# Cross attention and expert layer on one core: stacked products of rounded halves, and a mask added by matmul

## The chip, the cores and the metric

The kernel runs on one core of a Trainium2 chip. The metric is the device time in microseconds (us). Five engines matter: PE (TensorE, matmuls), DVE (VectorE), ACT (ScalarE), POOL (GpSimd) and SP (SyncE, which issues DMAs). ACT and POOL can issue DMAs too.

## The reference

```python
# x, ctx: (8, 256, 128) f32; 8 heads of 16
q = _layernorm(x); k = v = ctx
ig, fg = gates(concat([q, k, v]))                      # (8, heads, 256)
F = cumsum(log_sigmoid(fg))
log_D = where(tril, F[:, :, :, None] - F[:, :, None, :] + ig[:, :, None, :], -inf)
D = exp(log_D - max(log_D, -1))
C = einsum('bhsd,bhtd->bhst', qh, kh) / sqrt(16) * D
h = einsum('bhst,bhtd->bhsd', C / (normalizer(C) + 1e-6), vh)
x = x + head_norm(h) * norm_w
x = x + ffn(_layernorm(x))    # 2 shared experts and the top 4 of 16 routed ones, width 64, gelu
```

## The kernel before

The 8 batches of 256 tokens are worked in 4 pairs (`i`). Attention has 16 units (`u`): unit u is four heads (`q` = 0 or 1) of batch u // 2, so a pair has four units. Batches have two tiles of 128 tokens; within a tile the attention is computed exactly, and what earlier tokens of the batch give comes by a state matrix (`make_state`), so all four-head blocks that are masked are 128 x 128 on the diagonal.

Each engine runs a loop over slots `v` with an order written out by hand; engines meet at semaphores. In slot v PE does `exponents(v + 1)` (logs of the decay D in PSUM tile `pE`, from rounded high and low parts `Gst`, `Mst`), at some slots `turn_queries`, `gates` and `turn_heads`, then `heads(v - 1)` (C times values), `products(v + 1)` (queries times keys, PSUM tile `pQK`), and at every fourth slot `turn_rows`. ACT exponentiates `pE` into D (`decay`), copies queries out of PSUM (`take_queries`, to `qT`) and heads (`take_heads`). POOL sets the elements of D above the diagonal to zero (`causal`) and signals `D_ready`; VectorE multiplies C = pQK x D (`weigh`), makes the gate rows of the next pair at each third slot of a pair (`gate_rows`, with a running maximum `Mrow`), and normalizes heads. POOL also adds the finished heads to x (`finish`), copies values (`values`), and takes the low halves of weights and activations.

Keys have their heads in two copies, even and odd, with zeros between (`keys`, 32 rows for two heads), which 32 small DMAs load at the start. A product has 32 rows of keys and queries in full precision; one such instruction is two rows of the profile.

After unit 15 come 36 chunks of the expert layer (`up`, `gelu`, `weigh_experts`, `down`).

## Time and profile before

| | us |
|---|---|
| time, median of 3 runs (lowest, highest) | 166.95 (166.94, 168.11) |
| the profiled execution: time, span | 166.88, 165.2 |
| PE, DVE, ACT, POOL busy | 146.9, 112.1, 108.2, 103.0 |
| attention, first product of pair 1 to pair 2 to pair 3 | 34.24 to 52.82 to 72.16 |

The span is what the profile covers, and 1.7 us of the time lie around it. Busy time is counted by instructions; a busy PE is not one at its peak. Idle time of an engine costs only where another waits for it.

### The profile page before, as it was taken

How to read it: one execution, taken by the hardware profiler on the slowest of the kernel's cores; microseconds unless marked ns; L12 is line 12 of the kernel's file. 1: busy time of each engine (PE TensorE's matmuls, PEld its weight loads, DVE VectorE, ACT ScalarE, POOL GpSimd, SP SyncE). 2: the span in 40 equal slices, each digit the busy share in tenths (PEclk: the TensorE clock that was granted, in tenths of full speed). 3: DMA queues.
4: the chain of work that ended last, by engine and by line, in shares of the span. 5: the costliest groups of instructions: out<-in, count | busy, mean ns of one | idle time of the engine just before them, and what ended most of it. 6: DMA issues, size and time to landing. Idle time of an engine off the chain costs nothing.

```text
span 165.2 us, 3468 instructions
## 1 busy us (share of the span) xinstructions
PE 146.9 (89%) x1145; PEld 106.6 (65%) x1145; DVE 112.1 (68%) x334; ACT 108.2 (65%) x228; POOL 103.0 (62%) x106
## 2 busy tenths in 40 slices
PE   6778789899998899999969969969959999999991
PEld 2244577677767677677747646557847888887830
DVE  2569278988899979797799988632289354553701
ACT  3263828495767778796654587287988887877801
POOL 8706662222560908749999298659756897987910
PEclk9999999999999999999999999999999999999999
DMA  5978990000000000000000000000000993994202
GB/s 152 288 195 274 275 250 12 0 6 0 4 0 0 4 0 0 4 2 0 4 2 4 2 0 0 2 0 0 4 0 20 248 223 92 235 228 119 63 1 64
DMA packets 10864, 11.47 MB, mean 69 GB/s; under 512 B 1200, under 2 KB 7360, under 8 KB 10848
## 3 DMA queue, kind: packets, MB, share of 16 engines
q1 hardware_dynamic: 10608, 10.69, 25.3%
q10 hardware_dynamic: 240, 0.57, 1.2%
q8 instruction: 9, 0.15, 0.4%
q14 instruction: 7, 0.06, 0.1%
HBM read 10.14 MB, written 1.11 MB: 68 GB/s over the span
## 4 chain that ended last, share of the span: by engine, by line
PE 48%; DVE 24%; POOL 8%; issue 7%; ACT 5%; DMA 4%; ACTq 1%; DVEq 0%; POOLq 0%
PE pQK L889 4%; DMA spread<-consts 4%; DVE C L1211 3%; PE pE L1005 3%; PE pE L1006 2%; PE pE L866 2%; PE pE L1007 2%; PE pT L1033 2%; PE pT L1035 2%; PE pT L1034 2%; PE pH L1033 2%; DVE Mrow L1169 2%; DVE vw L1202 2%; PE pH L1035 2%; PE pH L1034 2%
## 5 line engine op out<-in xcount | busy, mean ns | idle before, releaser
L449 POOL TENSOR_SCALAR_AFFINE_SELECT D<-D 128x1024 f32<-128x1024 f32 x16 | 18.1, 1129 | 26.7 <-ACT D L619 26.7
L1211 DVE TENSOR_TENSOR C<-pQK,D 128x1024 f32<-128x1024 f32 x16 | 19.4, 1213 | 6.2 <-POOL D L449 3.8
L706 ACT ACTIVATE sel<-spares 128x512 fp32r<-128x512 f32 x29 | 18.2, 627 | 4.3 <-PE pH L1035 2.4
L619 ACT ACTIVATE D<-pE 128x1024 f32<-128x1024 f32 x16 | 16.3, 1016 | 6.8 <-PE pE L870 6.7
L889 PE MATMUL pQK<-qT,keys 32*128 32x128 f32 x256 | 18.6, 282 | 1.3 <-DVE C L1211 0.7
L1348 DVE TENSOR_TENSOR spares<-pQK,spares 128x512 f32<-128x512 f32 x16 | 10.9, 684 | 12.2 <-ACT spares L696 8.0
L889 PEld LDWEIGHTS pQK<-qT,keys 32*128 32x128 f32 x256 | 15.7, 186 | 4.9 <-issue 4.9
L504 POOL TENSOR_TENSOR Mst<-spares,sel 128x512 fp32r<-128x512 f32 x10 | 13.0, 1305 | 5.7 <-ACT sel L706 5.7
L504 POOL TENSOR_TENSOR Gst<-spares,sel 128x512 fp32r<-128x512 f32 x10 | 12.9, 1294 | 3.1 <-ACT sel L706 2.8
L866 PE MATMUL pE<-sel,Gst 128*128 128x256 f32 x64 | 11.8, 306 | 2.7 <-DVE Gst L1173 2.1
L866 PEld LDWEIGHTS pE<-sel,Gst 128*128 128x128 f32 x64 | 8.6, 188 | 5.2 <-DVE Gst L1173 3.6
L504 POOL TENSOR_TENSOR sel<-spares,sel 128x512 fp32r<-128x512 f32 x9 | 11.6, 1293 | 0.1
L626 ACT ACTIVATE hT<-pH 128x256 f32<-128x256 f32 x16 | 6.1, 378 | 7.7 <-PE pH L924 7.7
L1005 PE MATMUL pE<-x2hi,up_hi 128*128 128x512 f32 x24 | 10.7, 445 | 0.0
L870 PE MATMUL pE<-Mst,sel 128*128 128x256 f32 x64 | 10.3, 282 | 0.0
L650 ACT ACTIVATE x2hat<-x_sb,shift,rstd 128x128 f32<-128x128 f32 x16 | 6.8, 484 | 4.6 <-DVE shift L1279 4.6
L1348 DVE TENSOR_TENSOR spares<-pQK,keys 128x512 f32<-128x512 f32 x8 | 5.5, 690 | 6.0 <-ACT pQK L696 6.0
L1007 PE MATMUL pE<-x2hi,up_lo 128*128 128x512 f32 x24 | 9.5, 394 | 0.0
L1006 PE MATMUL pE<-x2lo,up_hi 128*128 128x512 f32 x24 | 9.5, 394 | 0.0
L870 PEld LDWEIGHTS pE<-Mst,sel 128*128 128x128 f32 x64 | 8.7, 188 | 0.0
L493 POOL TENSOR_TENSOR x2lo<-x2T,x2hi 128x512 fp32r<-128x512 f32 x4 | 5.1, 1276 | 4.8 <-ACT x2hi L662 4.8
L921 PE MATMUL pH<-qdec,state 128*128 128x128 f32 x32 | 7.8, 326 | 0.0
(201 smaller groups left out, 397.3 us busy)
## 6 DMA issues: line engine op xcount, KB each, us to landing
keys<-gate_rows_hbm SPq DMA_DIRECT2D x8, 256.0 KB, 5.5
x_sb<-x SPq DMA_DIRECT2D x4, 256.0 KB, 5.1
ctxT<-ctx_cols SPq DMA_DIRECT2D x4, 256.0 KB, 4.9
ctx_sb<-ctx_rows SPq DMA_DIRECT2D x4, 256.0 KB, 5.3
keys<-ctx_cols SPq DMA_DIRECT2D x32, 32.0 KB, 3.7
D<-gate_rows_hbm SPq DMA_DIRECT2D x4, 256.0 KB, 4.3
C<-gate_rows_hbm SPq DMA_DIRECT2D x4, 256.0 KB, 7.1
out<-spares SPq DMA_DIRECT2D x3, 256.0 KB, 5.8
```

The costliest lines, as they stand in the source:

```text
L449: nc.gpsimd.affine_select(out=d, in_=d, pattern=[[0, UHEADS * TILES], [1, P]], compare_op=ALU.is_ge, fill=0.0, base=0, channel_multiplier= ...
L504: nc.gpsimd.tensor_tensor(gact_lo[n % 3], gact[n % 4], gact_hi[n % 3].bitcast(F32), ALU.subtract).then_inc(gact_lo_ready, 1)
L619: nc.scalar.activation(D[:, u % 2, :, :, :].rearrange("p h k s -> p (h k s)"), pE[:, :, :, :].rearrange("p h k s -> p (h k s)"), ACT.Exp). ...
L706: nc.scalar.activation(gact_hi[n % 3], gact[n % 4], ACT.Copy).then_inc(gact_hi_ready, 1)
L866: nc.tensor.matmul(pE[:, 2 * half:2 * half + 2, k, :], Gst[:, i % 2, k * P:(k + 1) * P], sel[:, r:r + 2, :], start=(k == 0), stop=False, s ...
L870: last = nc.tensor.matmul(pE[:, j, :, :], sel[:, bb * HEADS + q * UHEADS + j, :], Mst[:, i % 2, :], start=False, stop=True, skip_group_che ...
L889: last = nc.tensor.matmul(pQK[:, 2 * group + e, k, :], keys[rows, e, a + k * P:a + (k + 1) * P], qT[rows, i % 2, t:t + P], start=True, sto ...
L1005: nc.tensor.matmul(up_bank(n), up_hi[:, w], x2hi[:, t], start=True, stop=False)
L1006: nc.tensor.matmul(up_bank(n), up_hi[:, w], x2lo[:, t], start=False, stop=False)
L1007: nc.tensor.matmul(up_bank(n), up_lo[:, w], x2hi[:, t], start=False, stop=True).then_inc(up_in_psum, 1)
L1211: nc.vector.tensor_tensor(C[:, u % 2, :, :, :].rearrange(flat), pQK[:, :, :, :].rearrange(flat), D[:, u % 2, :, :, :].rearrange(flat), ALU ...
L1348: nc.vector.tensor_tensor(gact[n % 4], spread_bank(n), other, ALU.mult).then_inc(gact_ready, 1)
```

## The change

Two things are exchanged. First, `causal` on POOL goes. A matrix `later_r` with -1e30 for the later tokens is made once, and each unit's exponents get two matmuls of it with the identity, 512 columns each, into the same PSUM tile; `weigh` now waits for `exp_done`. Second, the products of pairs 1 to 3 (pair 0 keeps the old ones) are taken of rounded halves: queries and keys are split into a high half (by ACT: `high_queries`, `high_keys`) and a low half (by POOL: `low_queries`, `low_keys`). SP writes each half twice to HBM (`write_queries`, `write_keys`), and POOL reads them back by DMA as stacks (`stack_queries`, `stack_keys`): for a head 64 rows, with the four combinations of halves under each other, and two heads in the 128 rows, the queries with zeros where the other head's rows are. A unit then has 4 matmuls of 256 columns in the rounded type instead of 8 products. Buffers are shared anew (`spares` and most of `keys` are gone). The load of later x and ctx is issued earlier, the second pair's normalization, queries and gates are moved ahead at the start, and one warm-up matmul goes.

```diff
+        key_hi, key_lo = x2hi[:, 2 * PTOK:3 * PTOK], x2hi[:, 3 * PTOK:4 * PTOK]
+        query_hi, query_lo = x2lo[:, 2 * PTOK:3 * PTOK], x2lo[:, 3 * PTOK:4 * PTOK]
+        key_stack = sb("key_stack", [P, 2, GROUPS, PTOK], F32R)
+        halves_hbm = nc.dram_tensor("halves_hbm", (2, PAIRS, HEADS, 4, HD, PTOK), F32, kind="Internal").ap()
...
+            def write_queries(i):
+                to = halves_hbm[1, i]
+                sp.wait_ge(query_hi_ready, i)
+                for slot in (0, 1):
+                    sp.dma_start(to[:, slot, :, :], query_hi[:, :].bitcast(F32)).then_inc(queries_out[i - 1], 16)
+                sp.wait_ge(query_lo_ready, i)
+                for slot in (2, 3):
+                    sp.dma_start(to[:, slot, :, :], query_lo[:, :].bitcast(F32)).then_inc(queries_out[i - 1], 16)
+            def write_keys(i):
+                to = halves_hbm[0, i]
+                sp.wait_ge(key_hi_ready, i)
+                for slot in (0, 2):
+                    sp.dma_start(to[:, slot, :, :], key_hi[:, :].bitcast(F32)).then_inc(keys_out[i - 1], 16)
+                sp.wait_ge(key_lo_ready, i)
+                for slot in (1, 3):
+                    sp.dma_start(to[:, slot, :, :], key_lo[:, :].bitcast(F32)).then_inc(keys_out[i - 1], 16)
...
+            load_x(3)
+            load_ctx(3)
+            write_keys(1)
+            write_queries(1)
             for i in range(2, PAIRS):
-                load_x(i)
-                load_ctx(i)
-                load_keys(i)
+                write_queries(i)
+                write_keys(i)
...
+            def low_keys(i):
+                pool.wait_ge(key_hi_ready, i)
+                if i >= 2:
+                    pool.wait_ge(keys_out[i - 2], 64)
+                nc.gpsimd.tensor_tensor(key_lo[:, :], ctxT[:, i * PTOK:(i + 1) * PTOK], key_hi[:, :].bitcast(F32),
+                                        ALU.subtract).then_inc(key_lo_ready, 1)
+            def stack_queries(i):
+                pool.wait_ge(queries_out[i - 1], 64)
+                pool.wait_ge(stacks_zeroed, 2)
+                if i >= 3:
+                    pool.wait_ge(QK_in_psum, 4 * (i - 1))
+                for a in range(2):
+                    nc.gpsimd.dma_start(query_stack[i % 2][64 * a:64 * a + 64, :, a, :],
+                                        halves_hbm[1, i].rearrange("(g a) x d t -> a (x d) g t", a=2)[a]
+                                        ).then_inc(queries_stacked[i - 1], 16)
+            def stack_keys(i):
+                pool.wait_ge(keys_out[i - 1], 64)
+                if i >= 3:
+                    pool.wait_ge(QK_in_psum, 4 * (i - 1))
+                nc.gpsimd.dma_start(key_stack[:, i % 2, :, :],
+                                    halves_hbm[0, i].rearrange("(g a) x d t -> (a x d) g t", a=2)
+                                    ).then_inc(keys_stacked[i - 1], 16)
...
-            def causal(u):
-                pool.wait_ge(exp_done, u + 1)
-                d = D[:, u % 2, :, :, :].rearrange("p h k s -> p (h k) s")
-                nc.gpsimd.affine_select(out=d, in_=d, pattern=[[0, UHEADS * TILES], [1, P]],
-                                        compare_op=ALU.is_ge, fill=0.0, base=0,
-                                        channel_multiplier=-1).then_inc(D_ready, 1)
...
+            def high_queries(i):
+                if i >= 2:
+                    act_e.wait_ge(queries_out[i - 2], 64)
+                nc.scalar.activation(query_hi[:, :], pS[:, :], ACT.Copy, scale=HD ** -0.5).then_inc(query_hi_ready, 1)
+            def high_keys(i):
+                act_e.wait_ge(ctxT_loaded[i], 16)
+                if i >= 2:
+                    act_e.wait_ge(keys_out[i - 2], 64)
+                nc.scalar.activation(key_hi[:, :], ctxT[:, i * PTOK:(i + 1) * PTOK], ACT.Copy).then_inc(key_hi_ready, 1)
...
+                for half in range(2):
+                    nc.tensor.matmul(pE[:, 2 * half:2 * half + 2, :, :].rearrange("p h k s -> p (h k) s"), ident_r[:, :],
+                                     later_r[:, :].unsqueeze(1).to_broadcast([P, 2 * TILES, P]),
+                                     start=False, stop=False, skip_group_check=True)
...
+                    pe.wait_ge(queries_stacked[i - 1], 32)
+                    pe.wait_ge(keys_stacked[i - 1], 16)
+                    for group in range(2):
+                        g = 2 * q + group
+                        for k in range(TILES):
                             t = (bb * TILES + k) * P
+                            last = nc.tensor.matmul(pQK[:, 2 * group:2 * group + 2, k, :],
+                                                    key_stack[:, i % 2, g, t:t + P],
+                                                    query_stack[i % 2][:, g, :, t:t + P],
+                                                    start=True, stop=True, skip_group_check=True)
...
             def weigh(u):
                 dve.wait_ge(QK_in_psum, u + 1)
-                dve.wait_ge(D_ready, u + 1)
+                dve.wait_ge(exp_done, u + 1)
```

PE, from the second unit's heads of pair 1 on, before (line 889 is `products`, 866 and 870 are `exponents`):

```order
L924 MATMUL pH<-C,vx 32x128 x4
L889 MATMUL pQK<-qT,keys 128x128 [waits C_ready,keys_loaded1,qT_ready]
L889 MATMUL pQK<-qT,keys 128x128 x7
L866 MATMUL pE<-sel,Gst 128x2x128 [waits exp_done,split_G]
L866 MATMUL pE<-sel,Gst 128x2x128 x3
L870 MATMUL pE<-Mst,sel 128x256 [waits split_ready]
L870 MATMUL pE<-Mst,sel 128x256 x3
```

And now (`query_room` holds the query stacks; lines 1015 `products`, 976 to 987 `exponents`):

```order
L1051 MATMUL pH<-C,vx 32x128 x4
L1015 MATMUL pQK<-query_room,key_stack 128x2x128 [waits keys_stacked1,queries_stacked1,C_ready]
L1015 MATMUL pQK<-query_room,key_stack 128x2x128 x3
L976 MATMUL pE<-sel,Gst 128x2x128 [waits exp_done,split_G]
L976 MATMUL pE<-sel,Gst 128x2x128 x3
L982 MATMUL pE<-later_r,ident_r 128x512 x2
L987 MATMUL pE<-Mst,sel 128x256 [waits split_ready]
L987 MATMUL pE<-Mst,sel 128x256 x3
```

Eight products became four that wait for the stacks, and two mask matmuls stand between the two halves of the exponents.

POOL in the slots of pair 1, before (line 449 is `causal`, 458 to 468 `finish`, 433 `values`):

```order
L449 AFFINE_SELECT D<-D 128x1024 [waits exp_done] x5
L458 TENSOR_TENSOR y<-hc,hrstd 128x256 [waits hrstd_ready]
L463 TENSOR_TENSOR y<-y,cst 128x256 [waits out_steps]
L468 TENSOR_TENSOR x_sb<-y,x_sb 128x256 [waits out_steps]
L433 COPY vx<-ctx_sb 128x32x16 [waits hT_in_psum,ctx_loaded2]
L449 AFFINE_SELECT D<-D 128x1024 [waits exp_done] x2
```

And now (lines 488 and 496 are `low_queries` and `low_keys`, 506 and 515 `stack_queries` and `stack_keys`; `x2lo` and `x2hi` hold the halves of queries and keys):

```order
L488 TENSOR_TENSOR x2lo<-qT,x2lo 128x512 [waits queries_out1,query_hi_ready]
L496 TENSOR_TENSOR x2hi<-ctxT,x2hi 128x512 [waits keys_out1,key_hi_ready]
L506 DMA query_room<-halves_hbm 64x4x512 [waits stacks_zeroed,queries_out2]
L506 DMA query_room<-halves_hbm 64x4x512
L533 TENSOR_TENSOR y<-hc,hrstd 128x256 [waits hrstd_ready]
L538 TENSOR_TENSOR y<-y,cst 128x256 [waits out_steps]
L543 TENSOR_TENSOR x_sb<-y,x_sb 128x256 [waits out_steps]
L480 COPY vx<-ctx_sb 128x32x16 [waits hT_in_psum,ctx_loaded2]
L515 DMA key_stack<-halves_hbm 128x4x512 [waits keys_out2]
```

`finish` and `values` now stand behind the reads of the query stack and ahead of that of the key stack.

ACT in slot 5, before (line 619 is `decay`, 584 to 589 `take_gates`, 626 `take_heads`):

```order
L587 ACTIVATE soft<-soft 40x256 [waits softplus_steps]
L589 ACTIVATE soft<-soft,one 40x256 [waits softplus_steps]
L626 ACTIVATE hT<-pH 128x256 [waits h_in_psum,hT_in_psum]
L550 ACTIVATE logvar<-mv,eps_ln 128x4 [waits ln1_moments]
L555 ACTIVATE rstd<-logvar 128x4 [waits ln1_shift,ln1_logvar]
```

And now:

```order
L691 ACTIVATE soft<-soft 40x256 [waits softplus_steps]
L693 ACTIVATE soft<-soft,one 40x256 [waits softplus_steps]
L730 ACTIVATE hT<-pH 128x256 [waits h_in_psum,hT_in_psum]
L678 ACTIVATE x2hi<-ctxT 128x512 [waits keys_out1,ctxT_loaded2]
L641 ACTIVATE logvar<-mv,eps_ln 128x4 [waits ln1_moments]
L646 ACTIVATE rstd<-logvar 128x4 [waits ln1_shift,ln1_logvar]
```

The high half of the keys (line 678) is taken behind the heads of the pair's first unit.

## Rows read from the trace of the kernel before

**Rows 1.** The page: busy time, rate of the DMAs in 40 slices of 4.13 us, packets.

```profile
PE 146.9 (89%) x1145; PEld 106.6 (65%) x1145; DVE 112.1 (68%) x334; ACT 108.2 (65%) x228; POOL 103.0 (62%) x106
...
GB/s 152 288 195 274 275 250 12 0 6 0 4 0 0 4 0 0 4 2 0 4 2 4 2 0 0 2 0 0 4 0 20 248 223 92 235 228 119 63 1 64
DMA packets 10864, 11.47 MB, mean 69 GB/s; under 512 B 1200, under 2 KB 7360, under 8 KB 10848
```

**Rows 2.** Windows: stretch, its length, busy time of each engine, granted clock, DMA share, GB/s.

```profile
34.24:52.82 18.58, 17.75 (x210) 13.47 (x207) 16.75 (x42) 12.66 (x31) 7.10 (x8) 1.00 0.01 2
52.82:72.16 19.34, 18.31 (x210) 13.83 (x211) 17.15 (x43) 15.09 (x36) 11.12 (x12) 1.00 0.01 2
72.16:91.50 19.34, 17.66 (x201) 13.28 (x197) 16.77 (x58) 12.05 (x31) 17.35 (x19) 1.00 0.01 2
```

**Rows 3.** Waits: who waited for whom, us in total, times, longest.

```profile
PE pE L866 <- DVE Gst L1173: 2.1, 4, 0.6
```

**Rows 4.** Groups by line: busy us, mean ns, idle time before and its releaser.

```profile
L449 POOL TENSOR_SCALAR_AFFINE_SELECT D<-D 128x1024 f32<-128x1024 f32 x16 | 18.1, 1129 | 26.7 <-ACT D L619 26.7
...
L493 POOL TENSOR_TENSOR x2lo<-x2T,x2hi 128x512 fp32r<-128x512 f32 x4 | 5.1, 1276 | 4.8 <-ACT x2hi L662 4.8
```

**Rows 5.** Line 1169, the running maximum: ns lowest, median, highest; first and last start.

```profile
L1169 DVE TENSOR_TENSOR_SCAN Mrow<-Grow x4: 682/964/1417, 14.2 to 67.4; 40x256 f32<-40x256 f32 x4
```

**Rows 6.** Timeline of ACT and DVE, 17 to 20 us: start, length, instruction.

```profile
17.43 1.02 ACT L619 ACTIVATE D<-pE 128x1024 f32<-128x1024 f32 x1
18.35 0.39 ACT L612 ACTIVATE erow<-Mrow 40x128 f32<-40x128 f32 x1
19.73 1.23 DVE L1211 TENSOR_TENSOR C<-pQK,D 128x1024 f32<-128x1024 f32 x1 [3.18 <-POOL D L449]
```

**Rows 7.** Timeline of PE in the expert layer, two passes that follow each other.

```profile
98.45 0.40 PE L1005 MATMUL pE<-x2hi,up_hi 128*128 128x512 f32 x1
98.69 0.39 PE L1006 MATMUL pE<-x2lo,up_hi 128*128 128x512 f32 x1
```

**Rows 8.** Timeline of PE, products and exponents of a unit of pair 1.

```profile
39.67 1.16 PE L889 MATMUL pQK<-qT,keys 32*128 32x128 f32 x16
40.76 0.73 PE L866 MATMUL pE<-sel,Gst 128*128 128x256 f32 x4
41.33 0.64 PE L870 MATMUL pE<-Mst,sel 128*128 128x256 f32 x4
```

**Rows 9.** Timeline of ACT and POOL, 40 to 48 us.

```profile
40.09 0.59 ACT L574 ACTIVATE qT<-pS 128x512 f32<-128x512 f32 x1
44.15 0.62 POOL L458 TENSOR_TENSOR y<-hc,hrstd 128x256 f32<-128x256 f32 x1
45.30 0.38 ACT L626 ACTIVATE hT<-pH 128x256 f32<-128x256 f32 x1
46.48 0.60 POOL L433 COPY vx<-ctx_sb 128x512 f32<-128x512 f32 x1
```

**Rows 10.** Line 394, the five stores: ns of an issue, us from issue to landing.

```profile
L394 SPq DMA_DIRECT2D out<-spares x5: 372/400/595, 143.4 to 162.8; - x5
DMA to landing us min/median/max: 1.9/2.3/7.4
```

**Rows 11.** DMA issues: count, KB each, median us to landing.

```profile
out<-spares SPq DMA_DIRECT2D x3, 256.0 KB, 5.8
out<-spares SPq DMA_DIRECT2D x2, 128.0 KB, 1.9
```

**Rows 12.** Timeline of PE's weight loads in the warm-up at the start.

```profile
1.51 0.50 PEld L1060 LDWEIGHTS pE<-D 128*128 128x128 f32 x2 [1.51 <-DVE D L1363]
...
4.23 0.34 PEld L1060 LDWEIGHTS pE<-D 128*128 128x128 f32 x1 [0.52 <-issue]
...
6.07 0.19 PEld L1060 LDWEIGHTS pE<-D 128*128 128x128 f32 x1 [0.24 <-issue]
```

More of the change, by code:

```diff
@@ L227, in build @@
         keys_zeroed = sem("keys_zeroed")
-        keys_loaded = [sem(f"keys_loaded{i}") for i in range(PAIRS)]
+        keys_loaded = sem("keys_loaded")
+        stacks_zeroed = sem("stacks_zeroed")
+        key_hi_ready = sem("key_hi_ready")
+        key_lo_ready = sem("key_lo_ready")
+        query_hi_ready = sem("query_hi_ready")
+        query_lo_ready = sem("query_lo_ready")
+        keys_out = [sem(f"keys_out{i}") for i in range(1, PAIRS)]
+        queries_out = [sem(f"queries_out{i}") for i in range(1, PAIRS)]
+        keys_stacked = [sem(f"keys_stacked{i}") for i in range(1, PAIRS)]
+        queries_stacked = [sem(f"queries_stacked{i}") for i in range(1, PAIRS)]
         gates_in_psum = sem("gates_in_psum")
@@ L731, in _ @@
             take_queries(0)
+            first_rstd(1)
             take_gates(0)
-            first_rstd(1)
             high_rows(0)
+            take_queries(1)
+            high_queries(1)
+            decay(0)
             token_factors(0)
-            decay(0)
             query_factors()
-            take_queries(1)
+            high_keys(1)
             for v in range(SLOTS):
@@ L760, in _ @@
                     take_queries(i + 1)
+                    high_queries(i + 1)
+                if r == 1 and 1 <= i and i + 1 < PAIRS:
+                    high_keys(i + 1)
                 if r == 3 and i + 2 < PAIRS:
@@ L1094, in _ @@
                     turn_heads(v - 2)
[L1095 removed]
+                if r == 1 and 1 <= i and i + 1 < PAIRS:
                     gates(i + 1)
```

122 lines of the change are left out of this document (81 added, 41 removed).

## The prediction

> **What bounds the kernel now.** I read the busy table first: PE is busy for 89% of the span, GpSimd for 62% [rows 1]. Shares are averages over stages, so I cut the attention stage into the stretches between the first products of one pair of batches and of the next, at 34.24, 52.82 and 72.16 us [rows 2]. The stretches last 18.58, 19.34 and (to the end of attention) 19.34 us, and PE works 17.75, 18.31 and 17.66 us of them. So PE is the bound there, with 0.8 to 1.7 us of waiting a pair. GpSimd is busy for only 7.1, 11.1 and 17.35 us. The list of waits says the same of the selection: GpSimd waited 26.7 us for exponents to select on, while VectorE's one long wait for a selection is the 3.18 us before the very first C [rows 4, 6]. The DMA queues are quiet from 26 to 124 us: 1 to 3 GB/s in the stretches [rows 2]. The change puts its new traffic there.
>
> **The change part by part.** All sums are against the profiled execution: 166.88 us with a span of 165.2 us, which is the median of the runs shown (166.95 us) to 0.1 us.
>
> *Mask by matmul.* Two passes of 512 columns a unit are added to the exponents. The nearest rows are the passes of `up`, the same rounded type and width: four follow each other at a pitch of 0.23 us (98.45 to 98.69) [rows 7]. That is 0.46 us a unit, on PE, so on the path: 16 x 0.46 = 7.4 us. It removes 16 selections of 1.13 us from GpSimd [rows 4].
>
> *Stacked products.* Today a unit has 8 products, which are 16 rows of the profile, and the next instruction starts 1.09 us after the first (39.67 to 40.76) [rows 8]. The new unit has 4 of 256 columns in the rounded type. Four such passes start 0.57 us before what follows them (40.76 to 41.33, line 866) [rows 8]. So 0.52 us are saved, in units 4 to 15 alone, since pair 0 keeps the old products: 12 x 0.52 = 6.2 us. On PE the two edits together cost about 1.2 us: nearly nothing, and a loss of 1.8 us in the first pair against a gain of 0.06 a unit later. What may be won is in waits only.
>
> *Waits that go.* The first C waits for a selection: exponentials end at 18.45, C starts at 19.73 [rows 6]. Without it C starts about 1.2 us earlier, but the first pair's extra PE work eats most of it; I put the first product of pair 1 at 33.3 instead of 34.24, a gain of 0.9. In the later stretches a scan of VectorE takes 0.68 to 1.42 us [rows 5], the long ones while GpSimd selects, and PE waits 2.1 us in four places for what follows that scan [rows 3]. In the last stretch GpSimd works 17.35 of 19.34 us [rows 2] and is relieved of four selections. I take 2 us as the gain of that stretch (bounds 0.5 and 4: its PE idle time is 1.7, and the first up projections and router work behind it also wait on VectorE).
>
> *The new chain through memory.* This decides. The products of pairs 1 to 3 wait for `keys_stacked` and `queries_stacked`. Each pair writes 8 times 256 KB to HBM and reads 2 times 1 MB back: 4.2 MB, 12.6 MB in all, more than the 11.47 MB that the kernel moves now [rows 1]. I follow it from T, the first product of the pair before:
> - `high_queries` follows `take_queries`. That ends at 40.68, T + 6.4 [rows 9]; with the copy of 0.6, T + 7.0.
> - `low_queries` on GpSimd: a subtraction of this size takes 1.28 us [rows 4], T + 8.4. SP needs 0.4 to 0.6 us an issue [rows 10], so the last of four is out at T + 9.3.
> - `high_keys` stands behind `take_heads` of the pair's first unit, which ends at 45.68, T + 11.4 [rows 9]. With 0.6 for the copy and 1.3 for `low_keys` on GpSimd: T + 12.0 and T + 13.3; last key write issued at T + 14.2.
> - The rate of full queues: in the second to sixth slice of 4.13 us the loads ran at 195 to 288 GB/s, 256 on average [rows 1]. So 1.05 MB takes 4.1 us. Query writes: bytes from T + 7.6 to T + 11.7, and some 1.3 us until the semaphore, since 128 KB land 1.9 us after the issue [rows 11]: T + 13.0.
> - GpSimd, at slot 5: `low_keys` (to T + 13.3), two DMAs of queries, then `finish` and `values` (from 44.15 to 47.08 now, 2.9 us [rows 9]), and only then the wait of `stack_keys`. It stands there from about T + 17.5.
> - From T + 12.3 on, key writes and query reads share the engines: 2.1 MB, 8.2 us, so both end near T + 20.5. Then `stack_keys`: 1 us to issue, 4.1 us of bytes and the end of its landing: **T + 26**.
>
> Queued behind the waiting product on PE are `turn_rows` and the exponents of the next unit, so ScalarE and VectorE run dry too. The nearest rows bound it from both sides. If every write lands as the quiet 256 KB store did (2.3 us after its issue: the five stores have a median of 2.3, the two of 128 KB 1.9, the three of 256 KB a median of 5.8 and a longest of 7.4 [rows 10, 11]) and the reads run at 288 GB/s or a little over, the keys are out at T + 16.5, GpSimd comes at T + 17.5, and the stack stands at T + 22. If the landings are like the crowded one, 7.4 us for 256 KB [rows 10], it is T + 30. Today the stretches are 18.58 and 19.34, so two pairs give 26 - 18.58 = **+7.4** and 26.3 - 19.34 = **+7.0** (in the third GpSimd has a split of weights ahead too, a smaller subtraction than that of [rows 4]). Low end +3.4 and +2.7, high end +11.4 and +10.7.
>
> *Pair 1.* Its key halves are ready when `query_factors` and a copy are through, at about 20 us (`erow` ends at 18.74 [rows 6]). The loads fill the queues until then: today they run out after the sixth slice, by 25 [rows 1], and 24 small loads of keys fewer (0.8 MB, 3 us) make it 21. From 20.5 on 4.2 MB at 256 GB/s are 16.4 us; with the two latencies at the ends the stacks stand at 38.5. Today product 4 starts at 34.24 [rows 2]: **+4.3**, which swallows the gain of 0.9. Low end: not late at all, -0.9. High end +8.
>
> *The clock.* The granted clock reads 1.00 throughout [rows 2], but no PE wait of the attention stage comes near these stalls of 5 to 9 us. The weight loads of the first warm-up products start 0.86 us after one another at 4.23 (0.52 idle, 0.34 long) and 0.43 at 6.07 [rows 12]: a slow level and a full one, with PE idle before. At most the 3.9 us of products at the slow level (from 1.51 to about 5.4) come back after each of three stalls, costing half of them, 1.9 each; at least nothing. I take 1.0 each, **+3**.
>
> The Trainium skill, TensorE: Matmul & The Clock Gate, under "HAM oscillation", says that waits on DMA between bursts of matmuls throw PE back to half rate, each time anew. By that each stall would carry its full price, and the sum would be nearer 189 than 187. The warm-up rows agree with the two levels.
>
> **Sum:** 166.9 + 4.3 + 7.4 + 7.0 + 3.0 - 2.0 = 186.6; I say **186 us**. The other new work has cover: 6 subtractions (7.7 us) replace 18.1 us of selections on GpSimd, and the 6 copies of ScalarE (3.6 us) and the longer memsets at GpSimd's start stand on engines with 3 us and more idle a stretch [rows 2]; in the open each costs its own length once a pair.
>
> **The rivals.**
> - *A, the forecast:* writes and reads at the bulk rate; 180 to 190 us. For it: the rows of full queues. Against: none shows writes of this shape.
> - *B, writes on half of the engines:* the new writes have an outer dimension of 8 on the HBM side, where every large transfer of now has 128 or 64 partitions on both. If only 8 of 16 engines carry them, the rate is half. A store of 128 KB more took 0.4 us more (1.9 to 2.3 [rows 10, 11]), 328 GB/s, half of it 164: 6.4 us for 1.05 MB. Then pair 1 stands at about 42, +7.8, and the later stretches take 29.2, +10.6 and +9.9: 166.9 + 28.3 + 3 - 2 = **196 us**.
> - *C, quiet landings:* the low ends, with 1.0 for the clock: 166.9 + 0 + 3.4 + 2.7 + 1.0 - 2.0 = **172 us**. The short packets of x in today's load phase and its crowd may make 256 GB/s too low for 2 KB rows in a quiet phase.
> - *D, the chain is hidden and the change wins:* the stalls vanish and the waits go: 166.9 - 0.9 - 1.2 - 1.2 - 2 = **162 us**. It decides at the time between `high_keys` and the product: now 52.82 - 45.68 = 7.1 us. Copy, subtraction, two issues, one landing and a 1 MB read need 0.6 + 1.3 + 0.9 + 1.9 + 5 = 9.7 even when nothing else runs. Reads would have to take half of that, so I give it little.
>
> The Trainium skill, DMA: Bandwidth & Descriptors, under "Why a DMA increments its semaphore by 16 and not by 1", has the number of engines as the largest up to 16 that divides the slowest dimension of both sides. By that the writes run on 8, which is rival B. No row of the kernel before can show it.
>
> **How the numbers follow.** Chances: A 0.44, B 0.26, C 0.22, D 0.08. The 80% range drops D and the outer tails of B (to 203) and C: 171 to 198 us. A change within 1% is about what a measurement of this kernel can't tell from none. Faster by over 1% is most of D: 0.05. Within 1% (165.3 to 168.6) are the rest of D and the tail of C: 0.04. Slower 0.91.
>
> **What would show it.** In the new profile: (1) PE's first product of pairs 1, 2 and 3 (line 1015) with an idle time of 3 to 10 us ended by a DMA, and three holes in PE's row of slices. If there is none, D. (2) The write rows on SP: landing in about 2 us says C, 5 and more A or B; a DMA share near one half with full rate per engine says B. (3) Passes of line 982 at a pitch of 0.23 and four of line 1015 in about 0.5 us: the PE terms. (4) The granted clock below 1.00 behind the holes: the clock's term. (5) C starting at about 18.5, and VectorE's scans all near 0.68 us unless a subtraction of GpSimd falls on them. I am wrong above all if the 1 MB reads are much faster or slower than 5 to 6 us, or if the slots of ScalarE slide, since `high_keys` sets the start of it all.

## Result and the profile after

The changed kernel takes **206.7 us** (median of four runs, 205.0 to 208.5) against 167.5 us for the kernel before on the same chip: a ratio of 1.23, interval 1.223 to 1.240. The forecast was 186 us with a range of 171 to 198. The sign and the place were right, the size was not. The profiled execution took 208.5 us, with a span of 204.7 us. A ratio compares only fast executions, within 1.5% of the fastest of the kernel, and e1, e4 and e9 below have one such of four each (187.7, 192.5 and 173.5 us), so their medians stand 3 to 5 us above it and have no ratio.

The page has the rows of the slices that answer to [rows 1], and the granted clock with them.

```profile
PE   7677899309997009997405999989799699999993
PEclk9996999955999955799955589999999999999999
DMA  6998156990056990035993000000000039599111
GB/s 185 230 293 298 27 184 218 261 140 3 9 167 210 223 214 0 0 108 186 235 205 95 0 0 0 5 0 2 0 0 3 0 85 227 114 221 248 45 51 51
DMA packets 16575, 23.25 MB, mean 114 GB/s; under 512 B 1152, under 2 KB 7312, under 8 KB 16560
...
L1015 PE MATMUL pQK<-query_room,key_stack 128*128 128x256 f32 x48 | 10.2, 343 | 29.2 <-DMA key_stack<-halves_hbm 21.2
...
L982 PE MATMUL pE<-later_r,ident_r 128*128 128x512 f32 x32 | 11.8, 454 | 0.0
...
key_stack<-halves_hbm POOLq DMA_DIRECT2D x3, 1024.0 KB, 7.4
query_room<-halves_hbm POOLq DMA_DIRECT2D x6, 512.0 KB, 7.6
```

PE's row has three holes, each with the DMA row full in the same slices, and behind each hole the clock row reads 5. 11.78 MB more are moved than before. The products of line 1015 waited 29.2 us for their stacks.

The windows of the stretches (columns as in [rows 2]), cut at the first products of pairs 1, 2 and 3 at 45.70, 76.96 and 109.94 us, answer to [rows 2]. The short windows from 76.96 and from 109.94 go from the first to the second unit of a pair; the one from 57 to 63 holds only writes.

```profile
57.00:63.00 6.00, 4.81 (x48) 3.39 (x46) 5.42 (x9) 5.07 (x13) 1.27 (x1) 1.00 0.53 189
45.70:76.96 31.26, 19.35 (x167) 14.86 (x167) 16.58 (x42) 13.97 (x32) 9.33 (x12) 0.83 0.58 135
76.96:85.45 8.49, 8.49 (x44) 6.55 (x44) 4.02 (x14) 1.02 (x1) 0.00 (x0) 0.54 0.00 0
76.96:109.94 32.98, 21.32 (x171) 16.03 (x171) 16.55 (x42) 15.83 (x37) 14.03 (x16) 0.76 0.55 128
109.94:119.45 9.51, 9.51 (x48) 7.52 (x48) 3.99 (x12) 1.69 (x3) 1.01 (x1) 0.53 0.01 2
```

PE's rows around the second hole (start, length, line) show the stall, the half clock behind it, and at full clock the pitches that the forecast had used; they answer to [rows 7, 8].

```profile
52.92 0.75 PE L1015 MATMUL pQK<-query_room,key_stack 128*128 128x256 f32 x4
53.51 0.63 PE L976 MATMUL pE<-sel,Gst 128*128 128x256 f32 x4
53.97 0.63 PE L982 MATMUL pE<-later_r,ident_r 128*128 128x512 f32 x2
54.44 0.40 PE L987 MATMUL pE<-Mst,sel 128*128 128x256 f32 x2
...
76.96 1.19 PE L1015 MATMUL pQK<-query_room,key_stack 128*128 128x256 f32 x4 [10.70 <-DMA key_stack<-halves_hbm]
...
85.47 0.73 PE L1015 MATMUL pQK<-query_room,key_stack 128*128 128x256 f32 x4
```

Four stacked products take 0.59 us to the next instruction (52.92 to 53.51), two mask passes 0.47 (53.97 to 54.44). Behind the stall the same work, from the pair's first unit to its second, takes 8.5 us (76.96 to 85.47); before it took 5.43 [rows 2, 8].

The chain of the second pair, in order of time, on ScalarE, SyncE and GpSimd (answers to [rows 9, 10]). T is 45.70.

```profile
53.82 0.60 ACT L671 ACTIVATE x2lo<-pS 128x512 fp32r<-128x512 f32 x1
54.45 1.18 SPq L408 DMA_DIRECT2D halves_hbm<-x2lo  x2
55.81 1.93 SPq L411 DMA_DIRECT2D halves_hbm<-x2lo  x2
58.69 0.62 ACT L678 ACTIVATE x2hi<-ctxT 128x512 fp32r<-128x512 f32 x1
59.40 1.27 POOL L496 TENSOR_TENSOR x2hi<-ctxT,x2hi 128x512 fp32r<-128x512 f32 x1 [3.61 <-ACT x2hi L678]
61.07 2.20 SPq L421 DMA_DIRECT2D halves_hbm<-x2hi  x2
63.35 1.24 POOL L506 DMA_DIRECT2D query_room<-halves_hbm  x2 [2.69 <-DMA halves_hbm<-x2lo]
...
69.62 0.81 POOL L515 DMA_DIRECT2D key_stack<-halves_hbm  x1 [2.21 <-DMA halves_hbm<-x2hi]
```

And the start, PE's first wait, ScalarE's first exponentials and VectorE's first C (answer to [rows 6]):

```profile
16.48 1.12 PE L926 MATMUL pS<-cst,xhat 128*128 128x128 f32 x4 [2.34 <-POOL xhat L524]
20.14 1.02 ACT L723 ACTIVATE D<-pE 128x1024 f32<-128x1024 f32 x1 [1.43 <-PE pE L987]
21.27 1.22 DVE L1339 TENSOR_TENSOR C<-pQK,D 128x1024 f32<-128x1024 f32 x1 [4.84 <-ACT D L723]
```

Part of this start belongs to this execution alone. PE waits 2.3 us for GpSimd's normalization until 16.48. Behind that wait it works at half clock here, and in e6 below, which has the same instructions up to this point, at full clock:

```profile
16.50:20.30 3.80, 3.80 (x22) 3.35 (x26) 0.00 (x0) 1.25 (x3) 0.00 (x0) 0.55 0.82 272
16.50:20.30 3.80, 3.60 (x35) 2.75 (x35) 0.59 (x1) 2.79 (x5) 0.00 (x0) 1.00 0.89 297
```

The first C starts at 21.27 here and at 19.71 in e6. Over the profiled executions that keep the new order of the start and the mask by matmul it lies between 19.70 and 21.39. So 1.6 us of the time ahead of pair 1 are the clock of this execution, and not the chain.

### The profile page after: what moved, and what is told of

Same layout as the page of the kernel before. It is cut to its first block, busy times and chain, and to the rows that moved or that the text cites. A ratio compares the mean times of both kernels' runs of the same rounds, so it can differ in the third digit from the quotient of the medians.

```text
span 204.7 us, 3262 instructions
## 1 busy us (share of the span) xinstructions
PE 158.0 (77%) x1031; PEld 115.4 (56%) x1031; DVE 112.1 (55%) x336; ACT 111.5 (54%) x234; POOL 102.1 (50%) x109
## 4 chain that ended last, share of the span: by engine, by line
PE 35%; issue 18%; DMA 16%; POOL 14%; DVE 6%; ACT 5%; SPq 4%; DVEq 0%; POOLq 0%; ACTq 0%
DMA halves_hbm<-x2lo 10%; DMA key_stack<-halves_hbm 4%; POOL xhat L524 3%; PE pE L1132 2%; DMA x_sb<-x 2%; PE pE L1134 2%; PE pE L1133 2%; PE pT L1160 2%; PE pT L1162 2%; PE pT L1161 2%; PE pH L1160 2%; POOL query_room L506 2%; PE pH L1162 1%; PE pH L1161 1%; SPq L408 1%
## 5 line engine op out<-in xcount | busy, mean ns | idle before, releaser
L1015 PE MATMUL pQK<-query_room,key_stack 128*128 128x256 f32 x48 | 10.2, 343 | 29.2 <-DMA key_stack<-halves_hbm 21.2
L1015 PEld LDWEIGHTS pQK<-query_room,key_stack 128*128 128x128 f32 x48 | 7.6, 222 | 31.7 <-issue 31.7
L810 ACT ACTIVATE sel<-ctx_sb 128x512 fp32r<-128x512 f32 x29 | 18.2, 627 | 4.3 <-PE pH L1162 2.4
L488 POOL TENSOR_TENSOR x2lo<-qT,x2lo 128x512 fp32r<-128x512 f32 x3 | 3.8, 1275 | 28.7 <-ACT x2lo L671 28.7
L1476 DVE TENSOR_TENSOR ctx_sb<-pQK,ctxT 128x512 f32<-128x512 f32 x16 | 10.9, 684 | 12.1 <-ACT ctxT L800 7.5
L579 POOL TENSOR_TENSOR Mst<-ctx_sb,sel 128x512 fp32r<-128x512 f32 x10 | 13.0, 1301 | 5.8 <-ACT sel L810 5.7
L579 POOL TENSOR_TENSOR Gst<-ctx_sb,sel 128x512 fp32r<-128x512 f32 x10 | 12.9, 1293 | 3.1 <-ACT sel L810 2.8
L976 PEld LDWEIGHTS pE<-sel,Gst 128*128 128x128 f32 x64 | 10.4, 224 | 3.2 <-DVE Gst L1301 2.4
L982 PE MATMUL pE<-later_r,ident_r 128*128 128x512 f32 x32 | 11.8, 454 | 0.0
L579 POOL TENSOR_TENSOR sel<-ctx_sb,sel 128x512 fp32r<-128x512 f32 x9 | 11.6, 1291 | 0.1
L496 POOL TENSOR_TENSOR x2hi<-ctxT,x2hi 128x512 fp32r<-128x512 f32 x3 | 4.2, 1396 | 13.8 <-ACT x2hi L678 13.8
```

The source lines that it names most:

```text
L579: nc.gpsimd.tensor_tensor(gact_lo[n % 3], gact[n % 4], gact_hi[n % 3].bitcast(F32), ALU.subtract).then_inc(gact_lo_ready, 1)
L810: nc.scalar.activation(gact_hi[n % 3], gact[n % 4], ACT.Copy).then_inc(gact_hi_ready, 1)
L976: nc.tensor.matmul(pE[:, 2 * half:2 * half + 2, k, :], Gst[:, i % 2, k * P:(k + 1) * P], sel[:, r:r + 2, :], start=(k == 0), stop=False, s ...
L982: nc.tensor.matmul(pE[:, 2 * half:2 * half + 2, :, :].rearrange("p h k s -> p (h k) s"), ident_r[:, :], later_r[:, :].unsqueeze(1).to_broa ...
L1015: last = nc.tensor.matmul(pQK[:, 2 * group:2 * group + 2, k, :], key_stack[:, i % 2, g, t:t + P], query_stack[i % 2][:, g, :, t:t + P], st ...
L1476: nc.vector.tensor_tensor(gact[n % 4], spread_bank(n), other, ALU.mult).then_inc(gact_ready, 1)
```

## Experiments

Times are medians; the kernel before, timed beside each, lay at 166.9 to 167.3 us. A ratio is given with its 95% interval; the three kernels for which none could be formed have their range instead. "T" times are first products of pairs 1, 2, 3 in the profiled execution; a "stretch" is from one to the next.

**1. The writes spread over 128 rows** (e1_layout16).

```diff
-halves_hbm: (2, PAIRS, HEADS, 4, HD, PTOK)
+halves_hbm: (2, PAIRS, HEADS, HD, 4, PTOK)
-sp.dma_start(to[:, slot, :, :], ...)
+sp.dma_start(to.rearrange("h d x t -> (h d) x t")[:, slot, :], ...)
```

> The buffer in HBM is laid with head and depth outermost, so that each of the 24 writes has 128 rows of 2 KB on the HBM side where it had 8 heads outermost; the rows of the stacks come in another order, the same for keys and queries. Bytes, packets and sums are unchanged. Theory 1 (a write with an outer dimension of 8 uses 8 of the 16 engines, the DMA share of 0.52 at 186 GB/s in the write phases): the write phases now show a share near 1, four key writes take about 4 us where they took 6, the two stretches shrink from 31.3 and 33.0 to about 27 and 28.5, the first product of pair 1 comes at about 41 instead of 45.7, and the kernel takes 190 to 197 us. Theory 2 (HBM or the fabric gives no more than 190 GB/s to writes of this kind): the same 205 to 208 us.

Measured: **191.5 us** (187.7 to 192.5), 15.2 less than the changed kernel. T at 39.37, 63.79, 91.05: stretches of 24.4 and 27.3. A window with only writes in it:

```profile
24.50:27.50 3.00, 2.55 (x26) 1.97 (x22) 2.21 (x4) 1.19 (x4) 0.36 (x1) 1.00 1.06 362
```

Same bytes and same number of writes: a share of 1.06 at 362 GB/s where it was 0.53 at 189. Theory 1 holds, and more of the time went with it than I had expected. Not all of it is the writes themselves. The reads take their rows in another order too, so the window with only writes is what shows the writes apart; 1.1 us of the earlier first product (39.37 against 45.70) are the start's clock (first C at 20.17), and behind the first stall, now short, PE kept its clock (5.05 us to the second unit, 2.2 less than in the changed kernel). Behind the other two it lost the clock as before (7.4 and 9.4 us). The Trainium skill, DMA: Bandwidth & Descriptors, under "Why a DMA increments its semaphore by 16 and not by 1", lets the slowest dimension of both sides set the number of engines, 8 for the old layout and 16 for this one; the trace agrees, with these two shares.

**2. The whole chain left out** (e2_no_chain).

```diff
-write_keys(...), write_queries(...), stack_keys(...), stack_queries(...)
+nc.gpsimd.memset(key_stack[:, :, :, :].bitcast(F32), 0.0)
```

> The changed kernel without the writes to HBM and the reads of the stacks: the split copies and subtractions stay, the products of pairs 1 to 3 run on stacks of zeros, so that their data are left out. Theory 1 (the chain through memory is the whole loss): no wait of PE above 1.5 us after the start, granted clock 1.00 throughout, stretches of 18 to 19 us, and 162 to 167 us in all. Theory 2 (part of the loss is in the new order of the start, in the mask's passes or in the copies on ScalarE): 170 us or more with no stall on a DMA.

Measured: **170.0 us**, ratio 1.015 (1.007 to 1.023). The chain is worth 36.7 of the 39.2 us lost. But what is left is a loss, where the forecast's other terms together had a gain: T at 36.10, 56.86, 77.75, stretches of 20.8 and 20.9 where the kernel before has 18.58 and 19.34, though a pair's passes are 1.84 us more and its products 2.08 less. Theory 2 is true of the rest; experiments 6 to 8 look for it.

**3. The mask alone** (e3_mask_only): the kernel before, lines 982 to 984 of the new one added, `causal` dropped.

> The kernel before with the mask alone: two passes a unit in place of the selection, keys and products as before. Theory 1 (PE bounds every stretch, its passes cost 0.46 us a unit, and the selection's removal gives back 1.2 us at the first C and up to 3 us of waits): 169 to 172 us. Theory 2 (the selection slowed VectorE's scans and held up the last stretch by more than the passes cost): 163 to 167 us. Theory 3 (the passes are taken up by PE's idle time): within 1% of 167 us.

Measured: **169.1 us**, ratio 1.011 (1.004 to 1.017). T at 34.74, 54.14, 74.38. The 7.4 us of passes cost 1.8: of 1.84 us a pair, the middle stretches show 0.8 and 0.9. The rest is taken up by idle time of PE and by waits that went (the first C at 18.17, the last stretch 0.6 us shorter). The value lies at the edge between theories 1 and 3.

**4. Where the key half starts** (e4_early_keys, then with the wide layout e5_both, then with the read moved as well, e9_keys_first).

```diff
-if r == 1 and 1 <= i and i + 1 < PAIRS: high_keys(i + 1)
+if r == 2 and i + 2 < PAIRS: high_keys(i + 2)
 ...
 # e9_keys_first only, GpSimd, at the head of slot r == 0
+stack_keys(i + 1)
 low_queries(i + 1)
```

`low_keys` and `stack_keys` move with it, the key copy of pair 1 goes ahead of its query scaling, and SyncE writes keys first.

> The changed kernel with the key half of the chain a whole pair earlier: the key copy of pair 1 stands ahead of its query scaling on ScalarE, that of pair 2 and 3 one pair ahead in slot 2, and SP writes keys first. Nothing is left out and all bytes are the same. Theory 1 (the late start of the key copy at T + 13.6, behind eight slots of ScalarE, sets the end of the chain): keys are stacked before the queries, the stall of pairs 2 and 3 falls from 10.6 us to 3 to 5, stretches of 24 to 26 us, and 190 to 195 us in all. Theory 2 (the queues are the bound: 2.1 MB written at 186 GB/s and 2.1 MB read at 190 to 240 in a pair are 20 to 22 us whatever the order): stretches of 22 us at the least and, with the crowd of other transfers, still 28 to 30, so 200 us or more.

> The layout that spreads each write over 128 rows, and the key half of the chain a whole pair earlier, together; nothing is left out. Theory 1 (two terms of the chain were sized wrong, the rate of the writes and the start of the keys, and both are mended here): the chain of a pair then is the query half alone, about 17 us from the first product of the pair before (copy at T + 7, out by T + 12, 7 us of reading at 6.5 to 6.9), so that it hides in stretches of 20.8 us; PE waits under 2 us for stacks after pair 1, and the kernel takes 172 to 177 us. Theory 2 (each pair's 4.2 MB on shared queues at 190 to 260 GB/s take 16 to 22 us wherever they stand): stretches of 23 us or more and 180 us or more.

> The kernel with the wide layout and the early keys (183.4 us), and in it the read of the key stack of pairs 2 and 3 issued at the head of GpSimd's slot, ahead of its wait for the query copy, where it stood behind that and fell on the query writes; nothing is left out. Theory 1 (the read of 1 MB beside the writes makes them land in 6.3 instead of 3 us): queries are out at T + 12, stacked by T + 19.5, PE waits under 1 us for stacks of pair 2, the stretches go from 23.0 and 24.9 to 20.8 to 22, and the kernel takes 174 to 179 us. Theory 2 (the bytes of a pair fill the queues wherever they stand): stretches of 23 us and more, 181 us or more.

Measured: e4 **197.0 us** (192.5 to 200.1), e5 **183.4 us**, ratio 1.098 (1.092 to 1.104), e9 **176.7 us** (173.5 to 177.5). In e4 keys no longer end the waits, queries do (17.7 us in two places), T at 42.11, 72.72 and 103.87. The stretches, 30.6 and 31.2, are those of neither theory: the early start of the keys took only 0.7 and 1.8 us off them while the slow writes were still there, and of the 3.6 us at the first product 1.6 are the start's clock (first C at 19.71). In e5 the stretches are 23.0 and 24.9, 1.4 and 2.4 less than in e1; GpSimd waited 6.5 us for query writes that ran beside the 1 MB read of keys. In e9 that read comes first, and the stretches are 21.3 and 22.3. Windows of e9 in the second pair:

```profile
42.00:43.00 1.00, 1.00 (x13) 0.54 (x11) 1.00 (x5) 0.52 (x1) 0.00 (x0) 1.00 1.27 422
...
48.00:49.00 1.00, 1.00 (x9) 1.00 (x10) 0.92 (x3) 0.94 (x3) 0.00 (x0) 1.00 0.75 244
49.00:50.00 1.00, 1.00 (x8) 0.91 (x8) 1.00 (x3) 0.96 (x4) 0.00 (x0) 1.00 0.03 4
...
55.00:56.00 1.00, 1.00 (x6) 0.90 (x4) 1.00 (x5) 0.54 (x2) 1.00 (x3) 0.50 1.52 195
```

```profile
38.47 0.79 POOL L515 DMA_DIRECT2D key_stack<-halves_hbm  x1 [2.77 <-DMA halves_hbm<-x2hi]
51.42 1.25 POOL L506 DMA_DIRECT2D query_room<-halves_hbm  x2 [5.18 <-DMA halves_hbm<-x2lo]
```

The key stack, read alone, moves at up to 422 GB/s and is over 5 us after its issue. The query stack, two DMAs of 64 partitions each with key writes beside them, moves at 195 with the share at 1.52: more is in flight, and it goes slower. And the query writes end at 49, but GpSimd is released at 51.42. Of the 6.5 us from the first write's issue (44.91) to that release, 2.4 us are tail. e5 by itself fell where theory 2 had it, 6 us above the range of theory 1. But e9 refutes what theory 2 gives as the reason, queues that are full wherever the bytes stand: the same bytes, otherwise placed, gave 6.7 us, and the time lies in the range of e9's theory 1.

**5. Is it the kind of read?** (e10_sp_reads: stacks read by SyncE's queue; e13_pool_plain: by GpSimd's without conversion; both on e1_layout16.)

```diff
-nc.gpsimd.dma_start(key_stack[:, i % 2, :, :], ...)
+sp.dma_start(key_stack[:, i % 2, :, :].bitcast(F32), ...)         # e10
+nc.gpsimd.dma_start(key_stack[:, i % 2, :, :].bitcast(F32), ...)  # e13
```

> The kernel with the wide layout alone (191.5 us), its stacks read by SyncE's queue as plain bytes instead of by GpSimd's as DMAs with a kind of data to kind of data conversion (fp32 to fp32r); nothing is left out. Theory 1 (the 2 KB packets of GpSimd's queue take 171 ns where those of the writes take 84): reads of 1 MB land in 3.5 to 5 us instead of 6.5, the stretches fall from 24.4 and 27.3 to about 22 and 24, and 183 to 188 us in all. Theory 2 (HBM gives reads of these rows no more): packets and landings as they were, 189 to 193 us.

> The kernel with the wide layout alone (191.5 us), its stacks read by GpSimd's queue as before but into views declared fp32, so that the DMA converts nothing; nothing is left out. Theory 1 (the conversion makes the packets slow): packets near 90 to 120 ns, landings of 4 to 5 us, 183 to 188 us in all. Theory 2 (it is GpSimd's queue, or HBM): no difference from 191.5, within 1.5 us.

Measured: **189.8 us** (ratio 1.127, 1.119 to 1.135) and **193.5 us** (ratio 1.155, 1.145 to 1.166), against 191.5; landings of the 1 MB 7.0 and 7.0 us, against 6.5. Both first theories fall: neither the queue nor the conversion sets the rate.

**6. The clock** (e6_fill). On the changed kernel:

```diff
 else:
+    if u % 4 == 0:
+        for _ in range(30 if i == 1 else 42):
+            nc.tensor.matmul(spread_bank(0), ident_r[:, :], later_r[...], start=True, stop=True, ...)
     pe.wait_ge(queries_stacked[i - 1], 32)
```

> The changed kernel with passes of no use (30 ahead of the first product of pair 1, 42 ahead of those of pairs 2 and 3, 0.23 us each, so 7.0 and 9.8 us) where PE otherwise waits for the stacks; they stand behind the wait for C and are overwritten by the products. Theory 1 (idle PE loses its clock, and 2 to 4 us a stall are paid behind it): granted clock 1.00 behind the stalls, the next product 5 to 5.5 us after the first instead of 7.2, 8.5 and 9.5, and 197 to 201 us in all. Theory 2 (the time behind a stall goes in VectorE and ScalarE, which ran dry, and the clock only shows it): the same 205 to 208 us, or more by what the passes overrun.

Measured: **195.7 us**, ratio 1.170 (1.163 to 1.176): 11.0 us less by adding work. T at 43.99, 73.60, 103.64. The windows behind the three stalls:

```profile
43.99:49.05 5.06, 5.06 (x44) 3.93 (x44) 3.28 (x10) 1.02 (x1) 0.00 (x0) 1.00 0.00 0
73.60:78.64 5.04, 5.04 (x44) 3.92 (x44) 3.30 (x10) 1.02 (x1) 0.00 (x0) 1.00 0.00 0
103.64:109.13 5.49, 5.49 (x48) 4.29 (x49) 3.49 (x10) 1.69 (x3) 1.00 (x1) 1.00 0.01 3
```

Clock 1.00 and 5.1, 5.0 and 5.5 us to the next unit, against 7.2, 8.5 and 9.5 at 0.66, 0.54 and 0.53. PE still waited for the stacks, 0.8 to 1.5 us. Theory 2 is refuted. But not all of the 11.0 us is the clock behind the stalls: these three windows differ by 9.7 us, 3.2 a stall, and from the first product of pair 1 to the end of the span e6 is 8.7 us shorter (150.3 against 159.0), 2.9 a stall. The other 1.7 us of the profiled executions lie ahead of the first product and are the start's clock, which the added passes can't reach.

**7. The start and the last bit** (e8_mask_first; e14_old_start).

```diff
 # e8: the kernel before, GpSimd keeps units 1 to 15
+for half in range(2 if u == 0 else 0): <mask pass>
 # e14: e2 with, on PE,
-turn_queries(1); exponents(0); gates(1); exponents(1)
+exponents(0); turn_queries(1); exponents(1)
 # and the old order on ScalarE and VectorE too
```

> The kernel before with the mask by matmul in unit 0 alone; units 1 to 15 keep GpSimd's selection. Theory 1 (the selection costs time only where VectorE waits for it, before the first C, and the passes cost PE 0.46 us a unit everywhere else): first C 1.2 us earlier, and 165.8 to 167.0 us, 0.2 to 0.8% below the kernel before on the same chip. Theory 2 (the start is bound by something else, GpSimd's normalisation or the loads): no difference within 0.3%.

> The kernel without the chain (170.0 us; the products of pairs 1 to 3 run on stacks of zeros, so their data are left out), with the start in the order of the kernel before: exponents of unit 0 ahead of the turn of the queries of pair 1, token factors and decay ahead of the second query scaling, three warm-up gates, and the gates of pair 1 in slot 1. Theory 1 (the new order of the start costs time of its own, C of unit 0 at 21.3 against 19.7): first product of pair 1 at 34.5 to 35 instead of 36.1, and 168.3 to 169.2 us. Theory 2 (what is late at the start is made up by waits behind it): 169.6 to 170.5 us.

Measured: e8 **167.3 us**, ratio 1.0005 (0.997 to 1.004). Its first C does start at 18.25 instead of 19.73 [rows 6], but PE then runs at half clock from 22.4 to 25.9, behind waits of 0.54, 0.51 and less, and unit 2's products come at 27.15 where they came at 25.93. In this execution (168.2 us) the gain was given back within 7 us. That isn't the whole account: six of the twelve executions of e8 had a granted clock of 0.998 or more throughout, and they took 166.5 to 167.1 us, as the kernel before did at that clock (166.7 to 167.1). What took the gain in those isn't shown. e14 took **169.5 us**, ratio 1.012 (1.006 to 1.019): the first C at 18.52, the pair's first product at 35.12, 1.0 earlier than in e2, and 0.5 us less in all, between the theories. Its span is shorter by more, 166.6 against 168.0 us in the median, since the time outside the span rose from 2.0 to between 2.3 and 3.6 us. So the new order of the start costs 0.5 us of the time and 1.4 of the span; why the two differ is open.

**8. GpSimd's subtraction** (e7_no_key_low: left out for pairs 2 and 3; e16_late_split: moved behind the values).

```diff
 # GpSimd, in the slot with r == 1
-low_keys(i + 1)
 finish(...); values(i + 1)
+low_keys(i + 1)      # e16 only
```

> The kernel without the chain, and without GpSimd's two subtractions for the keys of pairs 2 and 3 (1.27 and 1.67 us at 47.6 and 68.4 in the one without the chain); what is left out is the data of the products of pairs 1 to 3 as there, and those low halves. Theory 1 (the subtraction pushes GpSimd's normalisation onto VectorE's gate rows, whose operations then take 0.8 instead of 0.42 us, Gst comes late and PE waits 2.1 us and then works at half clock): the waits of PE on Gst fall under 0.7 us, stretches of 18 to 19 us instead of 20.8, and 165 to 167 us in all. Theory 2 (PE has become too fast for VectorE, so that it waits whatever GpSimd does): the stretches stay above 20 us and the kernel at 169 to 171.

> The kernel without the chain (170.0 us; same data left out), with GpSimd's subtraction for the keys of pairs 2 and 3 behind its normalisation and values of that slot instead of ahead of them. Theory 1 (not the subtraction's 1.3 us but its place decides, since it pushes the normalisation onto VectorE's gate rows): the waits of PE on Gst fall under 0.8 us, and 166.5 to 168 us, as without it (167.1). Theory 2 (any 1.3 us more of GpSimd beside VectorE's chain costs the same): 169.5 to 170.5 us.

Measured: **167.1 us**, ratio 0.998 (0.995 to 1.001), stretches 17.9 and 19.2; and **168.3 us**, ratio 1.006 (1.002 to 1.010), stretches 18.4 and 19.1. VectorE's gate rows in e2, where GpSimd works from 47.64 to 52.6 without a pause:

```profile
50.08 1.22 DVE L1278 TENSOR_TENSOR_SCAN Mrow<-Grow 40x256 f32<-40x256 f32 x1
51.32 0.77 DVE L1282 TENSOR_TENSOR Gst<-Grow,Gst 40x256 fp32r<-40x256 f32 x1
```

```profile
47.64 1.27 POOL L487 TENSOR_TENSOR x2hi<-ctxT,x2hi 128x512 fp32r<-128x512 f32 x1 [3.62 <-ACT x2hi L660]
48.87 1.08 POOL L524 TENSOR_TENSOR y<-hc,hrstd 128x256 f32<-128x256 f32 x1
```

and in e7, where it is through by 48:

```profile
50.59 0.68 DVE L1276 TENSOR_TENSOR_SCAN Mrow<-Grow 40x256 f32<-40x256 f32 x1
51.31 0.42 DVE L1280 TENSOR_TENSOR Gst<-Grow,Gst 40x256 fp32r<-40x256 f32 x1
```

In e2 Gst is late, PE waits 2.09 us for it at 52.15 and then works at half clock until 55.5. In e7 it waits 0.72 and keeps its clock. A subtraction of 1.27 us, with the 3.62 us that GpSimd stands ahead of it for ScalarE's copy, cost 1.4 us a pair, and 1.7 of the 2.9 us come back by placing it otherwise. e16 lies between its two theories by time, and one wait for Gst of 1.2 us is left; by the span (medians 168.0 in e2, 164.4 in e7, 165.3 in e16) 2.7 of 3.6 us come back. So its theory 1 is right in the main: the place costs more than the length. The Trainium skill, SBUF — State Buffer, under "Who interferes with whom", says that a VectorE instruction with two inputs in SBUF contends with a GpSimd instruction that reads there. For Gst the trace agrees, 0.77 against 0.42.

**9. Stacks with the selection kept** (e11_stacks_free, e15_free_select), on e2: mask out, `causal` back; in e15 with the selection of unit 0 ahead of the memset and the subtraction.

> The kernel without the chain (170.0 us; the data of the products of pairs 1 to 3 are left out, they run on stacks of zeros), with GpSimd's selection back in place of the mask's passes. Theory 1 (VectorE and its sharing with GpSimd bound the stretches once PE is relieved): PE idles 2.5 to 4 us a stretch, stretches of 18 to 20 us, clock dips, 166 to 170 us. Theory 2 (PE's 6.2 us of saved products show in full): stretches of 16.5 to 17.5 us and 161 to 163 us, and then stacks with the selection, chain hidden, would beat the kernel before.

> The kernel without the chain and with GpSimd's selection in place of the mask (178.1 us, of which some 8 us are a late first C, since the selection of unit 0 stood behind a memset and a subtraction), with the selection of unit 0 ahead of both; the data of the products of pairs 1 to 3 are left out. Theory 1 (VectorE, shared with GpSimd, bounds the stretches): stretches of 19.5 to 20.5 us and 168 to 171 us in all. Theory 2 (with the start mended the saved products show): 163 to 165 us.

Measured: **178.1 us** (ratio 1.057, 1.045 to 1.070) and **169.9 us** (ratio 1.015, 1.005 to 1.024). e11's total says little: by my own placing its first C came at 23.36, 2.9 us later than in e15, PE then ran at half clock, and the first product of pair 1 came 10.4 us later (44.66 against 34.28). Its stretches, 19.7 and 20.5, already said what e15 then did, 20.0 and 20.3. Even with no chain at all and 6.2 us less on PE, the stacked products gain nothing: VectorE is busy for 18.9 of the first stretch's 20.0 us and 19.1 of the second's 20.3, PE for 17.0 and 17.9, with granted clocks of 0.91 and 0.92. The copies and subtractions of the split are still in e15, beside the selections, so it prices stacked products with their split; what the products alone would give was not measured.

No version beats the kernel before. The one without any chain took 170.0 us, so no repair of the chain alone could have; with the subtraction left out too it stands level (its span is 1 us shorter, but more time lies outside the span).

## Why the forecast was wrong, point by point

Against the profiled execution, the sum of the forecast and the trace:

| Term | forecast | measured |
|---|---|---|
| first product of pair 1 | +4.3 | +11.5 (45.70 - 34.24), 1.6 of it the start's clock |
| stretch of pair 1 | +7.4 | +12.7 (31.26 - 18.58) |
| stretch of pair 2 | +7.0 | +13.6 (32.98 - 19.34) |
| clock | +3.0 | inside the other rows: +8.7 to +9.7 by e6 |
| from pair 3 to the end of the span | -2.0 | +1.7 (94.76 - 93.04) |
| outside the span | 0 | +2.1 (3.8 - 1.7); in the other three executions 2.0 to 3.1 |

- **What fails first is the rate of the writes.** The forecast took 256 GB/s for them; they ran at 189 on half the engines. The case was on the table as rival B with 0.26, at 196 us. It was the true one. It was priced 10.7 us too low: 6.7 of that is the clock below (3.0 against 9.7). The rest lies in the reads, which it kept at the bulk rate, in the latency of 1.3 us and in the later start of the chain, and was not measured term by term. The price of the slow writes by e1 is 15.2 us by the medians, with the clock that came back behind the first stall in it; at 191.5 us e1 lies inside the forecast's range.
- **The clock was mis-sized**, 1.0 us a stall against 2.9 to 3.2 by e6. My upper bound of 1.9 was wrong as a bound: it took the length of the slow level from the first warm-up products [rows 12]. Behind the stalls, of 8.0, 10.7 and 10.5 us, PE worked some 4.9, 7.8 and 9.0 us at 0.50 before the clock was full again. The warning of the Trainium skill, TensorE: Matmul & The Clock Gate, under "HAM oscillation", that each such wait brings the slow level back, should have weighed more; the trace agrees, with 0.50 behind all three stalls.
- **Pair 1.** The first writes were issued at 22.84, not 20.5 (1.6 of that is the start's clock), GpSimd was released by the last of them at 37.93, and the query stack stood at 45.70 instead of 38.5.
- **The chain's times.** `high_queries` ended at T + 8.7 instead of 7.0, since PE worked at half clock behind T and ScalarE waited for it (T + 6.6 in e6, at full clock): the stall makes the next chain late. That loop between two terms, which the forecast added up as if they were apart, is missing from it. The last query write was out at T + 12.0 (9.3), because four issues took 3.3 us where I had 0.4 to 0.6 each, and GpSimd was released by the queries at T + 17.6 (13.0). `high_keys` ended at T + 13.6 (12.0), the last key write was out at T + 17.6 (14.2), the keys at T + 23.9 (20.5), and the read took 7.3 us (5.5): T + 31.3 instead of T + 26.
- **The order of the chain was right**: it ended on the keys in pairs 2 and 3, and GpSimd waited 2.2 us at `stack_keys` in pair 2; in pair 3 it came there late itself, behind a subtraction, and did not wait. But that `high_keys` "sets the start of it all" was too strong: a pair earlier it took 0.7 and 1.8 us off the stretches in the old layout (e4) and 1.4 and 2.4 in the wide one (e5).
- **The mask's and the products' passes** were right at full clock: 0.47 and 0.59 against 0.46 and 0.57. That they lie on the path in full was wrong for the mask (e3: 1.8 of 7.4 us) and for the products (e15: nothing of 6.2).
- **The waits that go.** The first C was late. It came at 21.27 here and at 19.7 where PE kept its clock, not near 18.5: PE now turns the queries of pair 1 ahead of unit 0's exponents and waits there 2.3 us for GpSimd, which the forecast did not follow (in the old order it came at 18.52, e14). The middle stretches lost time, since GpSimd's new subtraction and what it pushes back fell beside VectorE's gate rows; the forecast had called that work covered, and e7 prices it at 2.9 us. The gain of 2 us in the last stretch was right, and the half clock hides it. From pair 3's first product to the same heads behind the first `up` passes it was 19.3 us before and 21.0 after, but 17.0 in e6 and in e2, where PE keeps its clock. The ends of these stretches, in the kernel before, the changed one and e6:

```profile
91.48 0.43 PE L919 MATMUL pH<-C,vx 128*32 128x128 f32 x8
130.95 0.43 PE L1046 MATMUL pH<-C,vx 128*32 128x128 f32 x8
120.62 0.42 PE L1051 MATMUL pH<-C,vx 128*32 128x128 f32 x8
```

- **Rivals.** C (172) and D (162) are refuted: a read alone can be faster than C wanted (up to 422 GB/s in e9), but in the changed kernel none ran alone. The sum of D also takes off 1.2 us twice without a source, where the prediction's own 1.2 us of PE work is a cost.

Not settled: why the reads of the query stack are slow beside others (neither queue nor conversion, by e10 and e13; whether it is their 64 partitions or the crowd was not tried); why the same wait at the start costs the clock in some executions and not in others; what takes the gain in e8 at full clock; and why 2.0 to 3.8 us lie outside the span in the changed kernel, where it was 1.7 to 1.8 before.

## What to carry to other kernels

Before a scratch buffer in HBM is put into a chain, look at the outermost dimension of both sides of its DMAs: here a change of layout alone was worth 15 us of 207. Count a stall of TensorE twice, once as it stands and once for the clock behind it, and ask what that slow stretch makes late in turn; passes of no use in the stalls gave about 9 us back. Take off what the clock costs before calling a gain missing: the last stretch had its 2 us. And when GpSimd is freed of one task and given a shorter one, ask beside which VectorE instructions the new one falls: its place decided more than its length.
